# One graph network on eight cores: distance factors built by node, right vectors folded first, variances on GpSimd, one bias pass

### What is the reference?

```python
x = layernorm(x + gnn0(x, adj))   # 4 heads: e_i + e_j, leaky relu, mask adj > 0, softmax, attn @ h
x = layernorm(x + gnn1(x, adj))   # 4 heads: s_left + s_right + adj * we, leaky relu, softmax, bias
x = layernorm(x + gnn2(x, adj))
x = layernorm(x + gnn3(x, adj))   # x + relu(adj @ ln(x) @ W_rel + b_rel + ln(x) @ W_root)

def gnn2(x, mask):                # the distances are the part that is rebuilt
    h = relu(bn1(conv1(x)));  h = bn2(conv1d_17_taps(h))
    x_conv = relu(h + x)
    s = x @ w_se.T + b_se                         # 3 places for each node
    sq = sum(s * s, axis=-1)
    dist = sq[:, None] + sq[None, :] - 2 * s @ s.T
    A = exp(-dist) * mask
    x_nmp = A @ relu(x @ w_msg.T + b_msg)
    r, z = sigmoid(...), sigmoid(...)             # gates from x_conv, x_nmp and x
    return (1 - z) * tanh(... + r * ...) + z * x
```

### What does the change do?

The distance factors are built with nodes on the partitions. The three place columns are appended to the message matmul, so that the message tile is 131 columns wide. GpSimd squares them, splits places and squares into fp32r parts, and lays 21 terms for each side (7 groups of 3, a constant -0.5 in some). TensorE turns the 21 columns by four transposes, ScalarE copies them out, and two matmuls in fp32r over 21 rows replace those in fp32 over 96. The `b_rel` bias is written by one fp32r pass with its two parts in rows 0 and 32, in place of two passes. The scale and epsilon of the variances move from VectorE to GpSimd, ahead of the power. At the start only W0 and the right vectors lie in the first transfer; they are folded first, and the spreads stand ahead of the projections. The first adjacency comes in two transfers, and the second mask of it is made in a stage of its own. The lists of all five engines are newly ordered, and two warming matmuls stand behind the first transfer.

```diff
-    ("w0", P), ("a0l", P), ("a0r", P), ("ident", P),
+    ("w0", P), ("a0r", P), ("a0l", P), ("ident", P),
     ("w1", P), ("a1l", P), ("a1r", P), ("bias1", P),
-    ("conv1", P), ("wmsg", P), ("bmsg", P), ("wse", 96),
+    ("conv1", P), ("wmsg", P), ("wse", 96), ("bmsg", P),
...
-FIRST = OFFSET["ident"][0]
+FIRST = OFFSET["a0l"][0]
...
-        se = per_graph("se", [96, 2, N])
-        seL, seR = [t[:, 0, :] for t in se], [t[:, 1, :] for t in se]
+        factors = per_graph("factors", [P, NT, 2, TERMS], F32R)
+        factorsT = per_graph("factorsT", [TERMS, 2 * N], F32R)
...
-        msg = tiled(in_area(HALF + 5 * N, N))
+        msg = [v.rearrange("p (t d) -> p t d", t=NT) for v in in_area(HALF + 4 * N + 2 * PAD, NT * (MS + SE))]
...
-            load_adj(0)
+            for t in range(NT):
+                sp.dma_start(adj_sb[0][:, t, :], adj[0][:, t, :]).then_inc(sem(f"adj_loaded_0_t{t}"), 16)
...
-            def places(g, name):
+            def message(g, name):
                 pe.wait_ge(sem("l2_xT"), g + 1)
                 if g == 0:
                     pe.wait_ge(sem("consts"), 16)
-                dst = claim(name, "s", "l2_se", g)
-                pe.matmul(dst[0:96, 0:N], c("wse"), x2T[g], start=True, stop=True).then_inc(sem("l2_s_full"), 1)
-            def message(g, name):
-                pe.wait_ge(sem("l2_xT"), g + 1)
                 dst = claim(name, "msg", "l2_msg_b", g)
                 for t in range(NT):
-                    mm = pe.matmul(dst[:, t * P:(t + 1) * P], x2T[g][:, t * P:(t + 1) * P], c("wmsg"),
+                    mm = pe.matmul(dst[:, t * MS:(t + 1) * MS], x2T[g][:, t * P:(t + 1) * P], c("wmsg", 0, MS),
                                    start=True, stop=True)
                 mm.then_inc(sem("l2_msg_full"), 1)
+            def place_bias(name):
+                pe.wait_ge(sem("ident_loaded"), 16)
+                pe.wait_ge(sem("consts"), 16)
+                dst = claim(name, "place_bias", "b_ext", 0)
+                pe.matmul(dst[:, 0:SE], c("bse")[0:SE, :].broadcast_to([SE, P]), ident[0:SE, 0:SE], start=True, stop=True)\
+                    .then_inc(sem("place_bias"), 1)
+            def turn_factors(g, name):
+                pe.wait_ge(sem("l2_factors"), g + 1)
+                dst = claim(name, "factors", "l2_factorsT", g)
+                for side in range(2):
+                    for t in range(NT):
+                        mm = pe.transpose(dst[0:TERMS, side * N + t * P:side * N + (t + 1) * P],
+                                          factors[g][:, t, side, :].bitcast(F32), ident)
+                mm.then_inc(sem("l2_factors_turned"), 1)
             def distances(g, name):
-                pe.wait_ge(sem("l2_se"), g + 1)
+                pe.wait_ge(sem("l2_factorsT"), g + 1)
                 dst = claim(name, "dist", "l2_near", g)
                 for t in range(NT):
-                    mm = pe.matmul(dst[:, t * N:(t + 1) * N], seL[g][:, t * P:(t + 1) * P], seR[g],
+                    mm = pe.matmul(dst[:, t * N:(t + 1) * N], factorsT[g][:, t * P:(t + 1) * P], factorsT[g][:, N:2 * N],
                                    start=True, stop=True)
                 mm.then_inc(sem("l2_dist_full"), 1)
...
-                pe.matmul(dst[:, 0:NT * P], ones_row[:], brel_hi[:], start=True, stop=False, skip_group_check=True)
-                pe.matmul(dst[:, 0:NT * P], ones_row[:], brel_lo[:], start=False, stop=False, skip_group_check=True)
+                pe.matmul(dst[:, 0:NT * P], ones_rows[:], brel[:], start=True, stop=False, skip_group_check=True)
...
-            spread(0, 0, 0, name="A"); project(0, 0, name="B"); spread(0, 1, 0, name="C"); project(0, 1, name="B")
...
+            def warm(n):
+                for _ in range(n):
+                    pe.matmul(bank_of["H"][:, 0:P], ones[:], ones[:], start=True, stop=True)
+            warm(WARM_UP)
+            pe.wait_ge(sem("w0_loaded"), 16)
+            warm(2)
+            spread(0, 0, 0, name="A"); spread(0, 1, 0, name="B"); project(0, 0, name="C"); project(0, 1, name="D")
+            spread(0, 1, 1, name="D"); spread(0, 0, 1, name="A"); project(0, 2, name="C"); project(0, 3, name="B")
+            turn_scores(0, 0, 0, name="E"); turn_scores(0, 1, 0, name="F"); spread(0, 0, 2, name="B")
...
+            message(0, name="A"); taps_high(0, 4, 0, name="G"); back01(1, 2, name="B"); taps_high(4, 8, 0)
+            turn_x2(1, name="A"); taps_high(8, 13, 0); conv1(1, name="E"); taps_high(13, 17, 0)
+            state_new(1, name="A"); taps_high(0, 4, 1, name="E"); turn_factors(0, name="A"); turn_x2(2, name="B")
+            taps_high(4, 8, 1); distances(0, name="A"); taps_high(8, 13, 1); taps_low(0, 9, 0); message(1, name="A")
...
-            def distance_rows(g):
-                act.wait_ge(sem("l2_s_full"), g + 1)
-                act.wait_ge(sem("se_margin"), g + 1)
-                s = place["s", g, None][:, 0:N]
-                act.activation(se[g][0:3, :, :], s[0:3, :].unsqueeze(1).broadcast_to([3, 2, N]), ACT.Identity,
-                               bias=c("bse")[0:3, :])
-                act.activation(seL[g][32:35, :], s[32:35, :], ACT.Square, bias=c("bse")[32:35, :])
-                act.activation(seR[g][64:67, :], s[64:67, :], ACT.Square, bias=c("bse")[64:67, :])\
-                    .then_inc(sem("l2_se"), 1)
+            def copy_factors(g):
+                act.wait_ge(sem("l2_factors_turned"), g + 1)
+                act.activation(factorsT[g][:], place["factors", g, None][0:TERMS, :], ACT.Copy).then_inc(sem("l2_factorsT"), 1)
...
-            def margins(g):
-                link(gp.memset(se[g][:], 0.0))
-                link(gp.memset(seL[g][64:67, :], -0.5))
-                gp.memset(seR[g][32:35, :], -0.5).then_inc(sem("se_margin"), 1)
-                gp.wait_ge(sem("se_margin"), g + 1)
...
-                var, rstd = (one[:, at * NT:(at + kinds) * NT].rearrange("p (k t) -> p k t", k=kinds)[:, :, tiles_slice(t)]
+                ts, n = tiles_slice(t), len(tiles_of(t))
+                mean_var = one[:, 6 * NT:8 * NT].rearrange("p (t two) -> p t two", t=NT)
+                mean, raw = mean_var[:, ts, 0], mean_var[:, ts, 1]
+                once, twice = one[:, 8 * NT:9 * NT][:, ts], one[:, 9 * NT:10 * NT][:, ts]
+                var, rstd = (one[:, at * NT:(at + kinds) * NT].rearrange("p (k t) -> p k t", k=kinds)[:, :, ts]
                              for at in (8, 10))
-                n = len(tiles_of(t))
                 gp.wait_ge(sem(f"l{k}_stats"), count(g, t))
+                if k == 2:
+                    gp.tensor_scalar(twice, raw, 1.0 + EPS, 4.0 * EPS * EPS, ALU.mult, ALU.add)
+                    link(gp.tensor_scalar(once, raw, 0.25, EPS, ALU.mult, ALU.add))
+                else:
+                    if k == 3 and t is None:
+                        gp.tensor_scalar(twice, mean, -1.0, 0.0, ALU.mult, ALU.add)
+                    link(gp.tensor_scalar(once, raw, 1.0, EPS, ALU.mult, ALU.add))
...
+            def constants(g):
+                link(gp.memset(factors[g][:].bitcast(F32), -0.5))
+            def distance_factors(g):
+                gp.wait_ge(sem("l2_msg_b"), g + 1)
+                place_, square, both = (msg[g][:, :, a:b] for a, b in ((D, MS), (MS, MS + SE), (D, MS + SE)))
+                left, right = factors[g][:, :, 0, :], factors[g][:, :, 1, :]
+                link(gp.tensor_tensor(square, place_, place_, ALU.mult))
+                link(gp.tensor_copy(left[:, :, 0:2 * SE], both))
+                high = left[:, :, 0:2 * SE].bitcast(F32)
+                gp.tensor_tensor(left[:, :, 2 * SE:4 * SE], both, high, ALU.subtract)
+                gp.tensor_tensor(right[:, :, 5 * SE:7 * SE], both, high, ALU.subtract)
+                gp.tensor_copy(left[:, :, 5 * SE:6 * SE], place_)
+                gp.tensor_copy(right[:, :, 0:4 * SE].rearrange("p t (k e) -> p t k e", k=2)[:, :, :, 0:SE],
+                               place_.unsqueeze(2).broadcast_to([P, NT, 2, SE]))
+                gp.tensor_copy(right[:, :, 4 * SE:5 * SE], square).then_inc(sem("l2_factors"), 1)
...
-            def extend0():
-                for r, side in enumerate("lr"):
-                    last = dve.tensor_tensor(wa[0][:, r, :], c("w0"), c(f"a0{side}"), ALU.mult)
-                link(last)
-                extend(0)
+            def extend0(r):
+                dve.wait_ge(sem("w0_loaded"), 16)
+                if r == 0:
+                    dve.wait_ge(sem("ident_loaded"), 16)
+                link(dve.tensor_tensor(wa[:, r, :], c("w0"), c("a0" + "lr"[r]), ALU.mult))
+                dve.tensor_reduce(w_ext[0][:, P + r * HEADS:P + (r + 1) * HEADS], wa[:, r, :].rearrange("p (h d) -> p h d", d=DH),
+                                  AX.X, ALU.add).then_inc(sem("w_ext0"), 1)
             def extend1():
                 dve.wait_ge(sem("wa1"), 1)
-                extend(1)
-            def extend(a):
```

(97 more changed lines are left out.)

150 lines of the change are left out of this document (72 added, 78 removed).

### Where does the old version spend its time?

How to read it: one execution, slowest core, us unless ns; L and a number is a source line. 1 busy time by engine, 2 the same in 40 slices (tenths; PEclk the granted TensorE clock), 3 DMA queues, 4 the chain that set the end, 5 groups by cost and what they waited for, 6 DMA issues and landing times.

```text
span 136.1 us, 3089 instructions; the slowest of 8 cores (133.1 to 136.1 us)
## 1 busy us (share of the span) xinstructions
PE 121.5 (89%) x1040; PEld 104.7 (77%) x1040; DVE 97.3 (71%) x374; ACT 88.0 (65%) x199; POOL 61.1 (45%) x126
## 2 busy tenths in 40 slices
PE   6798999997569989799899999999999999999840
PEld 6587878846348558479889969788999999999730
DVE  0359979799947999999367405828966459959992
ACT  3018999999798886599779726257434681155451
POOL 7600734959979999649310640210240001402461
PEclk9999999999999999999999999999999999999995
DMA  3999964220000000000000000000000000000013
GB/s 76 202 305 309 329 239 114 72 67 10 5 2 0 5 2 0 5 0 0 0 0 5 0 0 0 5 0 2 2 5 0 0 0 5 0 0 0 0 43 111
DMA packets 3614, 6.53 MB, mean 48 GB/s; under 512 B 400, under 2 KB 2320, under 8 KB 3472
## 3 DMA queue, kind: packets, MB, share of 16 engines
q1 hardware_dynamic: 3168, 6.02, 14.1%
q10 hardware_dynamic: 432, 0.33, 1.4%
HBM read 5.83 MB, written 0.52 MB: 47 GB/s over the span
## 4 chain that ended last, share of the span: by engine, by line
PE 61%; DVE 26%; issue 4%; DMA 3%; POOL 2%; ACT 1%; POOLq 0%; DVEq 0%
DVE area L896 6%; PE bank_B L367 4%; PE bank_B L373 4%; PE bank_B L368 4%; DVE stat L852 3%; DMA cst<-in_consts 3%; PE bank_D L305 3%; PE bank_D L367 2%; PE bank_D L368 2%; PE bank_D L373 2%; PE bank_F L367 2%; PE bank_F L373 2%; PE bank_F L368 2%; DVE area L929 2%; PE bank_C L287 2%
## 5 line engine op out<-in xcount | busy, mean ns | idle before, releaser
L781 POOL TENSOR_TENSOR stat<-stat,mhalf 128x2 f32<-128x2 f32 (+2 forms) x18 | 13.3, 744 | 39.3 <-DVE stat L859 24.2
L769 POOL TENSOR_SCALAR area<-area,small 128x256 f32<-128x256 f32 x48 | 23.7, 509 | 12.2 <-DVE small L912 12.1
L548 ACT ACTIVATE area<-area,he 128x256 f32<-128x256 f32 x64 | 27.1, 504 | 1.1 <-DVE small L896 1.0
L728 POOL TENSOR_TENSOR w_lo<-w_raw,w_hi 128x256 fp32r<-128x256 f32 x13 | 9.2, 741 | 0.0
L367 PE MATMUL bank_B<-h_hi,w_lo 128*128 128x256 f32 x34 | 8.9, 296 | 0.0
L368 PE MATMUL bank_B<-h_hi,w_hi 128*128 128x256 f32 x34 | 8.5, 282 | 0.0
L555 ACT ACTIVATE area<-bank_C 128x512 f32<-128x512 f32 x9 | 5.3, 592 | 3.0 <-PE bank_C L287 2.8
L367 PEld LDWEIGHTS bank_B<-h_hi,w_lo 128*128 128x128 f32 x34 | 6.4, 189 | 0.2 <-issue 0.2
L869 DVE TENSOR_SCALAR x<-area,stat 128x128 f32<-128x128 f32 x16 | 5.9, 410 | 0.8 <-POOL stat L781 0.8
L368 PEld LDWEIGHTS bank_B<-h_hi,w_hi 128*128 128x128 f32 x34 | 6.4, 189 | 0.0
L287 PE MATMUL bank_C<-cst,area 128*128 128x128 f32 x36 | 5.5, 276 | 1.0 <-POOL area L769 0.9
(11 more groups left out here) (400 smaller groups left out, 412.6 us busy)
## 6 DMA issues: line engine op xcount, KB each, us to landing
w_raw<-in_consts SPq DMA_DIRECT2D x1, 1664.0 KB, 13.1
adj<-in_adj SPq DMA_DIRECT2D x4, 256.0 KB, 7.4
adjT<-in_adjT SPq DMA_DIRECT2D x4, 256.0 KB, 2.9
cst<-in_consts SPq DMA_DIRECT2D x1, 697.0 KB, 9.8
x<-in_x SPq DMA_DIRECT2D x4, 128.0 KB, 9.3
out<-area SPq DMA_DIRECT2D x3, 128.0 KB, 1.8
xT<-in_xT ACTq DMA_DIRECT2D x2, 128.0 KB, 5.1
xT<-in_xT SPq DMA_DIRECT2D x2, 128.0 KB, 6.5
```

What stands on the lines that cost most here:

```text
L548: last = act.activation(low[g][:, hp, t, h, :], sc[g][:, hp, t, h, :], ACT.Prelu, bias=he[g][:, t, at:at + 1], alpha=SLOPE)
L728: last = gp.tensor_tensor(w_lo[:, at:at + step], w_raw[:, at:at + step], w_hi[:, at:at + step].bitcast(F32), ALU.subtract)
L769: last = gp.tensor_scalar(low[g][:, hp, t, h, :], low[g][:, hp, t, h, :], 1.0, small[a][g][:, 2, at:at + 1], ALU.mult, ALU.add)
L781: last = gp.tensor_tensor(rstd, var, mhalf[:, 0:kinds * n].rearrange("p (k t) -> p k t", k=kinds), ALU.pow)
```

### How fast was the old version?

| what | value |
|---|---|
| time, median of 3 runs | 138.67 us (138.41 to 139.11) |
| the profiled execution, its own time | 138.87 us |
| its span on the slowest core | 136.1 us (cores 133.1 to 136.1) |
| PE (TensorE) busy | 121.5 us, 89% |
| PE weight loads busy | 104.7 us, 77% |
| DVE (VectorE) busy | 97.3 us, 71% |
| ACT (ScalarE) busy | 88.0 us, 65% |
| POOL (GpSimd) busy | 61.1 us, 45% |
| chain that ended last | PE 61%, DVE 26%, issue 4%, DMA 3% |

### What was expected?

TensorE was taken to bound the kernel where the change acts most, between 60 and 100 us. 138.67 - 2.4 (TensorE) - 1.0 (start), nothing for the tail, gave 135.3 us, with 132.8 to 137.8 us holding it 8 times in 10.

### Did it help?

New time over old: 1.0079, so slower.

| | before | after |
|---|---|---|
| time, median (lowest to highest) of the runs made side by side | 139.01 us (137.81 to 149.23), 16 runs | 139.75 us (138.49 to 141.25), 16 runs |
| ratio after to before, 95% interval | | 1.0079 (1.0046 to 1.0113) |
| the profiled execution, its own time | 138.87 us | 140.36 us |
| its span on the slowest core | 136.1 us (cores 133.1 to 136.1) | 138.4 us (cores 136.0 to 138.4) |
| PE / DVE / ACT / POOL busy | 121.5 / 97.3 / 88.0 / 61.1 us | 122.0 / 92.3 / 85.0 / 69.3 us |

The kernel became slower by 0.8%, about 1.1 us by the ratio (0.7 us between the two medians); 135.3 us had been forecast.

The account below looks back on a forecast made before the run.

Parts of the forecast that it names:

- The rival that was named: New order and longer distance chain make TensorE wait 1.2 us a graph, losing 4.8 us: 140.1 us; slower over 0.5%: 0.13.
- TensorE's work for a graph: 60 to 100 us: place matmul -0.43, distance pair -0.62, four transposes +0.44, so -0.61 us a graph, -2.4 us for four.
- Start: Kernel's start: shorter first transfer, half the products, projection moved behind could bring up to 1.5 us; counted -1.0 us.
- Tail: Kernel's end: counted nothing; small variance operations leave VectorE but stand ahead of the power on GpSimd.

### Why the forecast of 135.3 us was wrong

The kernel was forecast to become 3.4 us faster: 2.4 us from matmuls that leave TensorE, 1.0 us from a shorter start, nothing from the tail. It became 1.1 us slower.

**Main cause of the measured outcome: TensorE's clock fell to the 1.2 GHz level between 30 and 48 us, on all eight cores, after waits that the new lists make.** TensorE had little to do in parts of the stretch from 28 to 42 us; on two cores it waited 2.4 us for a copy that ScalarE's new list puts behind twelve leaky activations (4.89 us). Afterwards four transposes took 0.85 us instead of 0.44 us, and an aggregate 3.32 us instead of 1.86 us. With 17 idle matmuls put into these waits, and nothing else changed, the clock read 1.00 throughout and the kernel took 137.85 us, ratio 0.9905 (0.9860 to 0.9950) instead of 1.0079 (1.0046 to 1.0113): 2.4 us. The kernel before, with fillers of the same kind, gained 0.7%, 0.9 us. So the change lost some 1.5 us through the clock, and by the intervals give or take 1 us; it is slower by 1.1 us. The spans of the slowest core say the same (medians of the runs): 136.7 us before and 136.25 us with fillers, 137.9 us for the changed kernel and 136.0 us with fillers, which leaves 1.9 - 0.45 us, some 1.4 us. That the order of the lists makes the waits is shown less directly: with the variances back on VectorE and the new lists kept, the clock fell on all eight cores as well; with the lists of before and all new operations it fell in this stretch on four of eight, and with the variances on VectorE besides on three; in the profile before on none. So most of it goes with the order and some may go with the new operations; no run has the old operations in the new order.

The clock was no term of the sum. The step that failed first is that the sum took its prices from 60 to 100 us, where TensorE is full at full clock, and asked nothing about the stretch before, whose order the diff rewrote.

The Trainium skill, "TensorE: Matmul & The Clock Gate", Part 1: The HAM clock gate, has the same two levels, 1.2 and 2.4 GHz, and says that the throttled one is the default, which activity releases. The rows agree: it fell after waits, and fillers kept it up.

Without the clock the forecast would still have failed. With fillers in both kernels the change is worth -0.4 us, where -3.4 us were forecast. The three terms below account for most of that.

**The rival that was named** was a slower kernel at 140.1 us, in which TensorE waits for the longer chain of the distances and for late scores, 1.2 us a graph. The time came near it, by another way. Between 60 and 120 us, where the distances are built, TensorE was busy for 59.3 of 60 us after; the chain of distances made it wait for nothing of note. New waits did come from the new order, but ahead of that, and it was their effect on the clock that cost.

**TensorE's work for a graph: right kind, wrong size.** Said was -0.43 us (place matmul) - 0.62 us (distance pair from 0.86 to 0.24 us) + 0.44 us (transposes) = -0.61 us. The timeline of TensorE after, on core 0, around one pair of distance matmuls over 21 rows (L376):

```profile
98.61 0.28 PE L386 MATMUL bank_E<-h_hi,w_hi 128*128 128x256 f32 x1
98.82 0.50 PE L376 MATMUL bank_G<-factorsT 21*128 21x256 f32 x2
99.25 0.38 PE L385 MATMUL bank_E<-h_hi,w_lo 128*128 128x256 f32 x1
99.47 0.28 PE L386 MATMUL bank_E<-h_hi,w_hi 128*128 128x256 f32 x1
```

and before, around one over 96 rows (L358, four records):

```profile
96.27 0.28 PE L368 MATMUL bank_D<-h_hi,w_hi 128*128 128x256 f32 x1
96.38 1.03 PE L358 MATMUL bank_C<-se 96*128 96x256 f32 x4
97.06 0.47 PE L367 MATMUL bank_D<-h_hi,w_lo 128*128 128x256 f32 x1
97.37 0.29 PE L368 MATMUL bank_D<-h_hi,w_hi 128*128 128x256 f32 x1
```

Passes of full height start 0.12 us after one another. From the pass ahead to the second one behind, 98.61 to 99.47 us is 0.86 us; less two passes (0.24 us) the pair costs 0.62 us, not 0.24. Before, 96.27 to 97.37 us is 1.10 us, less the same 0.24 us 0.86 us. The pair saved 0.24 us instead of 0.62: about 0.1 us was lost on either side of it, and some more within. The four transposes cost 0.42 to 0.55 us, 0.45 us on average, as priced. The sum is -0.43 - 0.24 + 0.45 = -0.22 us a graph, -0.9 us for four instead of -2.4. The failed step is the price of 0.12 us, which came from nine equal passes in a row and was used for two passes of another height among them.

The Trainium skill, "TensorEngine Tiling (Array Packing)", Key Properties, says that a change of tiling mode drains TensorE. The gaps around the 21-row pair would fit that, if 21 rows are another mode than 128; no run here isolates it.

**Start: -1.0 us forecast, on the slowest core right by luck.** On the core that is slowest in both profiles it came to -0.84 us. But there the spreads had run at half rate before (2.07 us for four passes, 1.03 us after), and the 0.91 us that the forecast put on the projection is of the same stretch; on core 2 it was 0.46 us. On the median core the first leaky activation came 0.7 us later than before. Three things in the trace show where the gain went. All are medians of the eight cores, and the three were not run apart.

- The first transfer let VectorE begin at 3.85 instead of 4.13 us: 0.3 us won, where core 0 shows 0.9.
- The first spread began at 5.38 instead of 5.13 us. The fold of the right vectors was done before that on every core (4.46 us on core 2), but TensorE stood in its warming matmuls, two of them new, until the spread.
- The mask on the last part of the first adjacency started at 7.14 us, when the second of its two transfers had landed; the one mask before started at 5.81 us. VectorE's new list folds the left vectors only behind the masks, and the projection needs them. Core 2 after:

```profile
7.09 0.29 DVE L903 TENSOR_SCALAR edge<-adj 128x256 f32<-128x256 f32 x1 [0.25 <-DMA adj<-in_adj]
...
7.62 0.29 DVE L868 TENSOR_REDUCE w_ext<-wa 128x4 f32<-128x128 f32 x1
...
8.01 0.70 PE L253 MATMUL bank_C<-w_ext,xT 128*128 128x136 f32 x4 [0.77 <-issue]
...
9.50 3.29 ACT L572 ACTIVATE area<-area,he 128x256 f32<-128x256 f32 x8
```

On six of the eight cores the first leaky activation started 2.41 to 2.44 us after this mask, whenever it came. The step that failed is that the sum asked how much shorter the first transfer and the products get, and not when the adjacency lands, which the masks and now the projection too wait for.

**Tail: 0 forecast, +1.0 us measured.** From the start of the last pass of the gates to that of the last normalisation it took 12.4 us before and 13.5 us after, on all eight cores. In the chain of waits of core 0 after (the first two rows are VectorE's work for graph 2):

```profile
121.97 0.44 DVE area L1067
...
123.79 0.41 DVE stat L885 x2
...
126.07 0.22 DVE stat L885
...
129.72 0.19 POOL stat L791
129.97 0.21 POOL stat L792
130.25 0.71 POOL stat L793
131.03 0.20 POOL stat L796
```

VectorE still does graph 2's blend and moments here, and the moments of graph 3 begin at 126.07 us, instead of 124.24 us in the kernel before, on a core whose last pass of the gates came 1.3 us later. Each layer 3 normalisation then takes four GpSimd operations in a row, 1.5 us from the first to the end of the last, where two stood before. With only the variances back on VectorE the tail was longer still (14.4 us). So in this order, the move to GpSimd wins 1.0 us of the tail, and what lengthens it by 2.0 us is another part of the change. VectorE's work in the tail points to its list: on core 0 it was busy for 10.9 of 12.4 us before, and for 13.1 of 14.4 us with the new lists and the variances on VectorE, 2.2 us more for the same kinds of operations, because graph 2's blend, moments and normalisation now stand there. With graph 2's stages moved ahead it was busy for only 10.3 us, but waited for TensorE, and the tail took 14.1 us; so no run shows the tail of before come back. The step that failed is that only the variances were weighed for the tail, and not what the new lists leave there; the cause by the list is argued from these figures and not isolated.

**How far the terms close.** At full clock, on the median core: start +0.7, TensorE's work -0.9, tail +1.0, sum +0.8 us. The median core's span in the runs with fillers was 134.4 us for the kernel before and 135.3 us for the changed one, +0.9 us. For the slowest core, which sets the time: -0.84 - 0.9 + 1.0 = -0.7 us, measured 138.19 to 137.85 us, -0.3 us (-0.4 us by the ratios). With 1.5 us for the clock that makes +0.8 us by terms and +1.1 us measured. The start terms are of one execution of each kernel, so this is a rough balance.

### What carries over to other kernels?

Where a change reorders a stretch in which TensorE waits, look at the granted clock of that stretch and the matmuls around each wait, in steps of some 2 us of the profile and on all cores: a lost clock can outweigh every matmul removed, and a few idle matmuls in the waits show its price in one run (2.4 us here). Price a short matmul from the starts of the passes around it, not from its neighbours' rate: two passes of another shape among full ones cost 0.62 us where 0.24 us were expected. And where the time is that of the slowest core, ask whether a gain seen on that core is also there on the median core.

### What did the runs show of the hardware that was not expected?

- Busy microseconds alone do not say which wait costs the clock. In the rows below, core 0 of the kernel before was busy for 1.67 of 4 us, and its clock stayed at 1.00. Core 0 after was busy for 2.44 of 4 us between 28 and 32 us, and then it fell.

```profile
32.00:34.00 2.00, 1.27 (x12) 1.10 (x11) 1.90 (x5) 2.00 (x7) 2.00 (x4) 1.00 0.00 0
34.00:36.00 2.00, 0.40 (x8) 0.18 (x9) 1.93 (x10) 1.68 (x4) 2.00 (x5) 1.00 0.04 8
```

- The granted clock can differ between executions of one program. Before, 22% of all cores in 31 runs had a mean clock under 0.98, after 69% in 15 runs, and in the three kernels with fillers none in 30 runs. That may be why the kernel before gained from fillers too, although its profile reads 1.00 in its waits.
- The first spreads of the kernel before took 2.07 us for four passes on two cores, where the others took 1.13 to 1.33 us, with a granted clock that reads 1.00 on all. In the profile of the same kernel with fillers six cores did so; five of these spanned 136.3 to 136.9 us and one 134.4 us, where the two others took 133.4 and 133.5 us. After, with the two new warming matmuls ahead, one core took 1.85 us, one 1.39 us and the others 1.03 to 1.13 us. Whether the warming matmuls did that was not run apart. The Trainium skill, "TensorE: Matmul & The Clock Gate", Seeing it yourself, warns that clock events in traces are not always reliable. That would fit, and no run here settles it.
- A start flag seems to reach beyond the columns of its matmul: fillers that wrote only columns 384 to 511 of a bank, which nothing else uses, changed the kernel's output, and the same bank held a bias that had been begun. The Trainium skill, "PSUM — Partial Sum Buffer", The four PSUM rules, says that such a first matmul clears the written bits of the whole 2 KiB bank. The changed output agrees.
- The time less the span of the slowest core was 2.0 to 3.1 us in runs of the kernel before, and 1.75 to 1.98 us in runs of the changed kernel, of its variants in the new order, and of the kernel before with fillers (medians 2.8, 1.85 and 1.97 us for the kernel before, the changed one, and the one before with fillers). With the lists of before and the new operations it was 1.8 to 2.7 us. This is not explained. So some 0.4 us of the 0.9 us that the kernel before gained from fillers lies outside the span of its slowest core.
